# Attention row maxima on Trainium2: five jobs of one bank per pair of heads, or four jobs over two banks and one bank

### What does this kernel compute?

```python
xn = _layernorm(x, axis=-1)                                  # x: (2, 1024, 512)
qkv = clip(einsum('bsd,ed->bse', xn, w_qkv), -8, 8)          # then layer norm of q and k
scores = einsum('bqhd,bkhd->bhqk', q, k) * HEAD_DIM ** -0.5
scores = where(causal, scores + bias, -inf)
probs = softmax(scores, axis=-1)
attn = einsum('bhqk,bkhd->bqhd', probs, v).reshape(B, S, D)
s = einsum('bsd,ed->bse', attn, w_out)
g = silu(ffn(xn))
return x + s * g
```

### Which lines change?

A pair's maxima are taken in four jobs, one for each group of queries, of 1024, 512, 768 and 256 columns, by one masked maximum each. They use banks 4 and 5 together and bank 6 by turns. The mask has 1024 columns in bf16; partial maxima and their combination are gone. The turns use bank 6 as long as maxima remain.

```diff
-MAX_JOBS = 5
-RING = 3
+MAX_JOBS = 4
...
-    plan = [("rows", 0, 0), ("max", 1, 0), ("max", 1, 1), ("exp", 0, 0), ("max", 1, 2), ("max", 1, 3), ("exp", 0, 1), ("max", 1, 4),
-            ("max", 2, 0), ("exp", 0, 2), ("rows", 1, 0), ("max", 2, 1), ("max", 2, 2), ("max", 2, 3), ("max", 2, 4)]
+    plan = [("rows", 0, 0), ("max", 1, 0), ("exp", 0, 0), ("max", 1, 1), ("exp", 0, 1), ("max", 1, 2), ("max", 1, 3),
+            ("max", 2, 0), ("exp", 0, 2), ("rows", 1, 0), ("max", 2, 1), ("max", 2, 2), ("max", 2, 3)]
     for n in range(1, PAIRS - 1):
         first, last = n // 2, n // 2 - 1
-        plan += [("exp", n, 0)] + maxima(n + 2, 0, 1) + [("exp", n, 1), ("rows", n + 1, 0)] + maxima(n + 2, 2, 3)
+        plan += [("exp", n, 0)] + maxima(n + 2, 0) + [("exp", n, 1), ("rows", n + 1, 0)] + maxima(n + 2, 1)
         if n % 2 == 1:
-            plan += [("pv", first, kb) for kb in EXPS[0]] + maxima(n + 2, 4) + [("exp", n, 2)]
+            plan += [("pv", first, kb) for kb in EXPS[0]] + maxima(n + 2, 2) + [("exp", n, 2)] + maxima(n + 2, 3)
             if n >= 3:
                 plan.append(("turn", (n - 3) // 2, 0))
         else:
-            plan += [("pv", last, kb) for kb in (4, 2, 6)] + maxima(n + 2, 4) + [("exp", n, 2), ("pv", last, 3), ("pv", last, 5)]
+            plan += [("pv", last, kb) for kb in (4, 2, 6)] + maxima(n + 2, 2) + [("exp", n, 2), ("pv", last, 3), ("pv", last, 5)]
+            plan += maxima(n + 2, 3)
         if n % 4 == 2 and n >= 6:
             plan.append(("channels", n // 4 - 1, 0))
...
-RING_BANK = [(6, 7, 0, 1, 2)[i] if i < MAX_JOBS else 4 + (i - MAX_JOBS) % RING if i <= LAST_MAX else 4 for i in range(len(RING_JOBS))]
+FIRST_BANKS = [(6, 7), (2,), (0, 1), (6,)]
+
+
+def ring_banks(i):
+    kind, n, k = RING_JOBS[i]
+    if i < MAX_JOBS:
+        return FIRST_BANKS[i]
+    if kind == "max":
+        return ((4, 5), (6,), (4, 5), (6,))[k]
+    return (6,) if i <= LAST_MAX else (4,)
+
+
+RING_BANK = [ring_banks(i) for i in range(len(RING_JOBS))]
...
-    return max((j for j in range(i) if RING_BANK[j] == RING_BANK[i]), default=-1)
+    return max((j for j in range(i) if set(RING_BANK[j]) & set(RING_BANK[i])), default=-1)
...
-        causal = sb("causal", [P, 2 * GK], F32)
+        causal = sb("causal", [P, QG * GK], BF16)
...
-        top = sb("top", [P, 2, 2, QG], F32)
+        top = sb("top", [P, 2, QG], F32)
...
-                    pieces = [[(3, 0, 512)], [(3, 512, 512)], [(2, 256, 512)], [(1, 0, 512)], [(2, 0, 256), (0, 0, 256)]][k]
+                    pieces = [[(3, 0, 512), (3, 512, 512)], [(1, 0, 512)], [(2, 0, 512), (2, 512, 256)], [(0, 0, 256)]][k]
...
-                    src, t = ring_bank(i), top[:, n % 2, :, :]
-
-                    def masked_max(cols, m):
-                        w = cols.stop - cols.start
-                        return v.tensor_tensor_reduce(src[:, cols], src[:, cols], causal[:, 2 * GK - w:2 * GK], 1.0, MASKED,
-                                                      ALU.add, ALU.max, t[:, 0, m:m + 1])
-
-                    if k == 0:
-                        v.tensor_reduce(t[:, 1, 3:4], src, AX.X, ALU.max).then_inc(ring_done, 1)
-                    elif k < 4:
-                        masked_max(slice(0, 512), 4 - k).then_inc(ring_done, 1)
-                    else:
-                        chained[0] += 1
-                        v.tensor_reduce(t[:, 1, 2:3], src[:, 0:GK], AX.X, ALU.max).then_inc(dve, 1)
-                        masked_max(slice(GK, 2 * GK), 0).then_inc(ring_done, 1)
+                    m = (3, 1, 2, 0)[k]
+                    src, w, t = ring_bank(i), GK * (m + 1), top[:, n % 2, :]
+                    v.tensor_tensor_reduce(src[:, 0:w], src[:, 0:w], causal[:, QG * GK - w:QG * GK], 1.0, MASKED,
+                                           ALU.add, ALU.max, t[:, m:m + 1]).then_inc(ring_done, 1)
+                    if k == MAX_JOBS - 1:
 
                         v.wait_ge(ring_done, i + 1)
-                        v.wait_ge(dve, chained[0])
                         if n >= 2:
                             v.wait_ge(rows_out, n - 1)
-                        v.tensor_reduce(m_cols[:, n % 2, :], t.rearrange("p x m -> p m x"), AX.X, ALU.max).then_inc(m_done, 1)
+                        v.tensor_copy(m_cols[:, n % 2, :], t).then_inc(m_done, 1)
```

More of the change, by code:

```diff
@@ L96 @@
 STAGE1 = ("X0 X1 K0 X2 K1 X3 K2 X4 K3 V0 X5 V1 Q0 X6 T00 V2 X7 T01 W0 W1 W2 W3 Q1 K4 T10 K5 T11 K6 K7 V3 V4 T20 V5 T21 "
-          "V6 Z0 M0 M1 M2 M3 M4 Z1 V7").split()
+          "V6 Z0 M0 M1 M2 M3 Z1 V7").split()
 JOBS = [x for x in STAGE1 if x[0] in "KVQZW"]
@@ L106 @@
            "f0 c6 f1 GQ0 RQ0 nQ0 eV2 c7 f2 f3 eW0 eW1 eW2 eW3 eQ1 gQ1 GQ1 RQ1 nQ1 eK4 gK4 f4 GK4 f5 RK4 nK4 eK5 gK5 f6 GK5 f7 RK5 nK5 "
-           "eK6 gK6 GK6 RK6 nK6 eK7 gK7 GK7 RK7 nK7 eV3 eV4 f8 f9 eV5 f10 f11 eV6 eZ0 M0 M1 M2 M3 M4 eZ1 eV7").split()
+           "eK6 gK6 GK6 RK6 nK6 eK7 gK7 GK7 RK7 nK7 eV3 eV4 f8 f9 eV5 f10 f11 eV6 eZ0 M0 M1 M2 M3 eZ1 eV7").split()
 SCALAR1 = ("x0 k0 x1 k1 h0 k2 k3 h1 x2 x3 v0 v1 sK0 h2 x4 h3 v2 v3 sK1 q0 x5 q1 h4 sK2 q2 q3 x6 h5 sK3 x7 h6 t0 t1 sQ0 h7 t2 t3 "
@@ L298, in ring_bank @@
         def ring_bank(i):
-            return bank[RING_BANK[i]]
+            banks = RING_BANK[i]
+            return psum[:, banks[0]:banks[-1] + 1, :].rearrange("p b w -> p (b w)")
         out_t, out_bank = bank[7], [bank[5], bank[6]]
@@ L440, in _ @@
                         rows = slice((2 * b + g) * QB, (2 * b + g + 1) * QB)
-                        pool.affine_select(out=causal[rows, GK:2 * GK], in_=causal[rows, GK:2 * GK], compare_op=ALU.is_ge, fill=MASKED,
+                        pool.affine_select(out=causal[rows, (QG - 1) * GK:QG * GK], in_=causal[rows, (QG - 1) * GK:QG * GK], compare_op=ALU.is_ge, fill=MASKED,
                                            base=STRIDE * QB * b + STRIDE - 1, pattern=[[-1, GK]], channel_multiplier=STRIDE).then_inc(consts, 1)
@@ L859, in _ @@
                 v.memset(warm_up[:, :], 0.0).then_inc(warm_set, 1)
-                v.memset(top[:, :, 1, :], MASKED).then_inc(dve, 1)
-                chained[0] += 1
                 at = {}
```

### What does the profiler show before the change?

How to read it: one execution, slowest core, us unless ns; L and a number is a source line. 1 busy time by engine, 2 the same in 40 slices (tenths; PEclk the granted TensorE clock), 3 DMA queues, 4 the chain that set the end, 5 groups by cost and what they waited for, 6 DMA issues and landing times. The chain is left out here.

```text
span 174.6 us, 3457 instructions; the slowest of 8 cores (170.4 to 174.6 us)
## 1 busy us (share of the span) xinstructions
PE 159.3 (91%) x1306; PEld 121.2 (69%) x1306; DVE 124.6 (71%) x335; ACT 82.2 (47%) x144; POOL 65.7 (38%) x63
## 2 busy tenths in 40 slices
PE   7589999989989999959888999999999999999970
PEld 2268887974867888848665777777777767778640
DVE  0687889999689875617399879797987969750143
ACT  3264544234536103600646556566566787657300
POOL 6167287134976603686404285700002222000002
PEclk9999999999999999996999999999999999999999
DMA  6999863016579999999999999900000000000003
GB/s 176 237 315 239 296 212 148 6 60 240 180 162 218 137 159 254 200 236 145 241 275 246 216 201 304 201 10 4 0 4 0 6 0 0 4 0 0 4 0 120
DMA packets 10511, 23.81 MB, mean 136 GB/s; under 512 B 1536, under 2 KB 1536, under 8 KB 9984
## 3 DMA queue, kind: packets, MB, share of 16 engines
q1 hardware_dynamic: 9824, 19.94, 47.5%
q0 software_dynamic: 384, 3.15, 8.3%
q10 hardware_dynamic: 288, 0.52, 1.3%
HBM read 14.69 MB, written 4.72 MB: 111 GB/s over the span
## 5 line engine op out<-in xcount | busy, mean ns | idle before, releaser
L607 ACT ACTIVATE p_region<-psum 128x1024 f32<-128x1024 f32 (+1 forms) x48 | 37.5, 812 | 27.1 <-PE psum L769 27.1
L974 DVE CUSTOM_DVE_ANT_0 psum<-psum,causal 128x512 f32<-128x512 f32 x64 | 38.5, 643 | 0.2 <-PE psum L733 0.2
L696 PE MATMUL psum<-region_k,xT 128*128 128x512 f32 x96 | 25.5, 419 | 0.0
L696 PE MATMUL psum<-region_v,xT 128*128 128x512 f32 x96 | 23.9, 399 | 0.0
L458 POOL TENSOR_TENSOR p_region<-full,p_region 128x512 fp32r<-128x512 f32 x12 | 15.6, 1314 | 21.5 <-DVE full L949 19.0
L696 PEld LDWEIGHTS psum<-region_k,xT 128*128 128x128 f32 x96 | 18.7, 201 | 4.1
L696 PEld LDWEIGHTS psum<-region_v,xT 128*128 128x128 f32 x96 | 17.7, 188 | 3.9
L794 PE MATMUL psum<-p_region,v_all 128*17 128x96 f32 (+7 forms) x512 | 20.2, 288 | 0.0
L794 PEld LDWEIGHTS psum<-p_region,v_all 128*17 128x17 f32 x512 | 12.2, 97 | 7.9 <-issue 1.3
L978 DVE TENSOR_REDUCE top<-psum 128x1 f32<-128x512 f32 x16 | 11.0, 689 | 8.7 <-PE psum L733 8.7
L519 POOL TENSOR_TENSOR wo_split<-wo_raw,wo_split 128x512 fp32r<-128x512 f32 x4 | 5.1, 1283 | 30.7 <-ACT wo_split L647 30.7
(11 more groups left out here) (111 smaller groups left out, 318.4 us busy)
## 6 DMA issues: line engine op xcount, KB each, us to landing
k_scratch<-p_region SPq DMA_DIRECT2D x12, 256.0 KB, 2.8
xt<-x_keys SPq DMA_DIRECT2D x8, 256.0 KB, 6.2
qbd<-p_region SPq DMA_DIRECT2D x5, 256.0 KB, 9.1
w_raw<-w_v SPq DMA_DIRECT2D x1, 1024.0 KB, 10.2
w_raw<-w_q SPq DMA_DIRECT2D x1, 1024.0 KB, 6.1
w_raw<-w_z SPq DMA_DIRECT2D x1, 1024.0 KB, 5.0
qbd<-aux_q POOLq DMA_DIRECT2D x4, 256.0 KB, 9.9
q_scratch<-p_region SPq DMA_DIRECT2D x4, 256.0 KB, 11.7
```

Source lines behind the costliest of these rows:

```text
L607: act.activation(prob[n % NPROB][:, EXP_AT[e]:EXP_AT[e] + EXP_COLS[e]], src, ACT.Exp).then_inc(exp_done, 1)
L696: mm = pe.matmul(dst, xT[:, a, c, tokens], w_split[which][:, w, c, :], start=(j == 0 and c == 0), stop=(j == 2 and c == DC - 1))
L974: return v.tensor_tensor_reduce(src[:, cols], src[:, cols], causal[:, 2 * GK - w:2 * GK], 1.0, MASKED, ALU.add, ALU.max, t[:, 0, m:m + 1])
```

### How fast was the old version?

| | |
|---|---|
| times of three runs | 175.89, 186.49, 188.37 us |
| profiled execution, its own time | 176.42 us |
| its span, slowest core (of 170.4 to 174.6) | 174.6 us |
| PE (TensorE matmul) busy | 159.3 us, 91% |
| PEld (TensorE weight load) busy | 121.2 us, 69% |
| DVE (VectorE) busy | 124.6 us, 71% |
| ACT (ScalarE) busy | 82.2 us, 47% |
| POOL (GpSimd) busy | 65.7 us, 38% |

### What was predicted before the run?

TensorE, 91% busy and issuing in fixed order, was taken to bound the attention loop; 7.2 + 0.8 - 2.5 gave about +5.5 us, +4.5 after some absorption, so 181 us from 176.4 us, between 175 and 192.

### Faster or slower?

The kernel now needs 8.5% more time.

The changed kernel took 195.75 us (median of five runs, 189.34 to 198.35) against 186.4 us before (175.48 to 188.37). The runs of 189.34 and 192.03 us give a ratio of 1.085 to the kernel before (95% interval 1.052 to 1.119). Measured once more beside the kernel before, as the last experiment, the kernel gave 1.087 (1.075 to 1.098). The change makes the kernel slower by about 15 us.

The account below looks back on a forecast made before the run.

Parts of the forecast that it names:

- The step that failed: VectorE's maxima in the attention loop: TENSOR_REDUCE kinds merge into wider masked maxima, saving about 0.3 us per pair, off the path.
- the sum: Attention loop total: 7.2 us at six turns plus 0.8 at channel turns minus 2.5 won, about +5.5, lowered to +4.5 us.
- The turn's wait: Odd pairs, bank 6: the turn waits for the 768- and 256-column jobs and read; 1.2 us lost each, 7.2 in six.
- two channel turns: Turns of finished channels, likewise behind a 256-column job: perhaps 0.4 us lost each, 0.8 us in the sum.
- That the six turns cost their whole delay: Six turns in the attention loop: 1.2 us of later start each, entered in full as 7.2 us lost.
- The 2.5 us to be won: TensorE's waits for VectorE ahead of maxima matmuls, 2.0 us in 50 us, should mostly go with two buffers: about 2.5 us won.
- The other side: Attention loop: VectorE paces it, its 0.3 us per pair over 14 pairs comes back, giving 172 us; chance of faster 0.14.
- the saving of 0.3 us a pair: VectorE in the attention loop: wider masked maxima without partial maxima save about 0.3 us per pair.

### Why was the prediction wrong?

**The direction was right, the size was not.** Slower was forecast, by 4.5 us (181 us, range 175 to 192). The changed kernel took 1.085 times as long as the kernel before, about 15 us more, and a second measurement gave a ratio of 1.087.

**The step that failed: "the two TENSOR_REDUCE kinds become parts of wider masked maxima and the partial maxima fall away ... VectorE saves about 0.3 us, off the path."** The diff also replaces the last TENSOR_REDUCE of each pair by a copy, and the sum gave that no term. VectorE's copy from SBUF to SBUF is held while GpSimd runs a cast; the TENSOR_REDUCE was not. This is the main cause of the measured outcome: with a maximum put back in place of the copy, and nothing else, the ratio was 1.041 in place of 1.087, about 8 of the 15 us (0.046 of 176.7 us). A copy alone added to the kernel before made that kernel about 3 us slower (1.018). In two profiles of the changed kernel 46 copies took more than 0.3 us, up to 3.46 in place of 0.17 us; all 46 began during a GpSimd cast and ended as it ended, and TensorE needs their result for the next pair's row. With the maximum put back, 28 of these instructions began during a cast and none took over 0.158 us.

The page before had what was needed to ask: GpSimd busy 65.7 us, with casts of 1.9 us each in its groups, running in the same stretch as the first pairs. An instruction that changes its kind, though it keeps its data, is a term of its own.

```profile
L498 POOL CAST qbd<-qbd 32x2048 fp32r<-32x2048 f32 x3 | 5.7, 1888 | 10.1 <-DMA qbd<-q_scratch 10.0
```

**Why the copy costs more than its waits.** On the slowest core TensorE waited 4.0 us for two copies, but the four early pairs in which they fell, while GpSimd still casts, took 6.9 us longer. Behind each wait, during which it was busy 0.69 of 2.26 us and 0.86 of 3.19 us, its mean granted clock was 0.69 for some 5 us, so part of the time it ran at 1.2 in place of 2.4 GHz. With the copy replaced the clock stayed at 1.00 there on every core. And the time is the slowest core's: a copy is held only where it meets a cast, which differs by core (one to four copies of over 0.3 us in the changed kernel's profile), and the unluckiest core of eight sets the result. So part of the size is chance: on four of the eight cores the same four pairs took no longer than before.

**The turn's wait was right in mechanism.** The prediction said that the turn of an odd pair would wait for the 768-column job, the 256-column job and its read, about 1.6 us after the 768 columns land. The trace shows 1.55 us after VectorE begins them. It priced six turns at 7.2 us and two channel turns at 0.8 us; TensorE's measured idle time there was 4.2 and 1.3 us, so the six were priced too high and the two too low. The ten late pairs took 5.3 us longer on the cores that no held copy reached there. That the six turns cost their whole delay fell too: with the copy already replaced, moving the turns ahead cut their wait from 4.2 to 1.3 us and the ten pairs by only 1.5 us. In one odd pair VectorE then began the 768 columns later and TensorE waited 0.26 us at the next pair's first maxima matmul; in the ten pairs such waits came to 0.8 us, from none. With a maximum in place of the copy the kernel still took about 7 us more than before, near the 8 us that the prediction gave the turns, but that is in part luck, as the terms were other ones: the first pair alone took 1.4 us longer on every core, and the sum had no term for it.

**The 2.5 us to be won did not come: the second step that failed.** TensorE's short waits for VectorE ahead of maxima matmuls (2.0 us in 50 us) were to go. These were waits of weight loads, which overlap the matmuls; in the same 50 us the profile before lists no wait of a matmul, so there was little to win. In the ten late pairs they fell from 1.8 to 0.8 us, and the weight loads' waits at the V product for ScalarE's copy of the output rose from 1.0 to 2.4 us, 0.48 in place of 0.25 us in an odd pair. The timelines of the kernel before and of the changed kernel show it:

```profile
124.02 0.94 PEld L794 LDWEIGHTS psum<-p_region,v_all 128*17 128x17 f32 x24 [0.25 <-ACT oT L623]
...
124.67 0.94 PEld L807 LDWEIGHTS psum<-p_region,v_all 128*17 128x17 f32 x24 [0.48 <-ACT oT L636]
```

**The other side.** That VectorE paces the loop, so that its saved time comes back (172 us), was not seen. Nor was the saving of 0.3 us a pair: with the copy replaced, VectorE was busy 124.7 to 125.0 us over the eight cores, against 124.3 to 125.4 us before, and the time stayed 4% above that of before.

**What stays open.** With the copy replaced and turns and channel turns moved, the ten pairs still take 50.1 us against 47.4 us. TensorE idles 3.3 us in them, against 0.5 us before: 1.1 us at turns and 0.8 us at maxima matmuls, both waiting for VectorE, and 1.2 us waiting for ScalarE. The first pair still takes 1.4 us more, with 1.3 us of waits for VectorE at maxima matmuls; no run changed that place. The waits for VectorE point to the two buffers of unequal jobs in place of three single banks; no run here put three buffers under the four jobs, since all eight banks are taken, so it is argued and not shown. Moving the turns alone, with the copy kept, also gave a ratio of 1.041 (1.055 by the medians), but its ten late pairs gained only 1.5 us; how much of the rest was chance in where copies met casts stays open. Nor is it settled whether the mean start of the loop, 1.5 us later in the changed kernel's profile, is more than the 0.92 us wait seen there.

### What carries over to other kernels?

Cost every instruction that changes its kind, the small ones first of all where a row or a flag for the next stage hangs on them: for VectorE ask what GpSimd runs at that time, and keep such a result in a reduction where a copy could be held. Before two users share a buffer, write down which job stands in front of the second user and when that job's reader will be done; where a wait is taken out, look for the next wait on the same engine before counting the gain. In a program on many cores, a hold that depends on which instructions happen to meet costs what the unluckiest core pays.

### What was not expected of the hardware?

A copy of 4 elements per partition on VectorE took 0.17 us by itself and up to 3.46 us beside a GpSimd cast of 3.6 us, shown as busy time of the copy; a TENSOR_REDUCE of the same data took 0.156 to 0.158 us in all 28 instances that began during such a cast. Two stretches of 2.26 and 3.19 us, in which TensorE was busy 0.69 and 0.86 us, were each followed by some 5 us at a mean granted clock of 0.69 on the changed kernel's slowest core.
